# Four transformer layers on one core: seams between layers overlapped, feed-forward copies ahead of the exponentials, the down projection one block to a half-step

## Chip, cores and metric

One NeuronCore of a Trainium2 chip runs one program, all in fp32. The metric is the device time of the program in microseconds (us).

## The reference

Four layers, one behind the other, on x of 4 batches x 512 tokens x 256 features, with 16 heads of 16. Each has a vector `cond` per batch that shifts, scales or gates, and a context of 512 tokens.

```python
# layer 0: norm, shift and scale by cond, rope, self-attention, cross-attention, gelu feed-forward (1024)
x = x + attn(rope(q), rope(k), v) @ sa_out_w.T
x = x + attn(rope(q), rope(k_ctx), v_ctx) @ ca_out_w.T
x = x + (gelu(xn @ ffn_w1.T + ffn_b1) @ ffn_w2.T + ffn_b2)
# layer 1: attention over the context, router over 3 experts, gate
x = x + g * (sum_e(prob_e * expert_e([nx, evidence, cond])) @ out_w + out_b)
# layer 2: as layer 0 without rope, with gates, tanh-gelu
# layer 3: self-attention in windows of 128, rolled by 64, then cross-attention
# over the 16 largest scores of each row, then a swiglu feed-forward
x = x + g_msa * window_attn(...)
x = x + g_mca * topk_attn(...)
x = x + g_mlp * (silu(a) * b @ w_m2 + b_m2)
```

## The kernel before

Each engine has its own program, written out by hand; engines meet only at semaphores (`Progress` objects that count by layer and batch). TensorE (PE) is `pe`, ScalarE (ACT) `act`, VectorE (DVE) `dve`, GpSimd (POOL) `pool`, and SyncE (SP) issues the loads. On each engine instructions run in the order of the program, so the place of a wait decides what stands behind it.

*Layers 0 and 2* are `soft_layer`. Eight phases (batch, self or cross) of 16 steps make one stream of 128 steps. In a step u, PE writes four `first_scores` (queries x keys), from which DVE takes row maxima (`maximum`), and five steps later four `second_scores`, the same scores transposed and shifted by the maxima, which ACT turns into exponentials (`exponential`) and PE multiplies by the values (`products`). Each step has two halves; after the two scores of each kind of a half come the fillers, in `first_half` and `second_half`, chosen by phase p and step c = u % 16: projections, norms, output projections. The feed-forward part of batch FFN_AT[p] lies in a *packed* phase p (3, 4, 7 and 8): eight `up` matmul blocks in steps c = 13 to 15, copied with their bias by ACT (`up_out`), one gelu over all 4096 columns at c = 0 of the next phase, and four `down` blocks, one for each 128 tokens, at c = 1, read by DVE (`ffn_added`). Parts 3, 4 and 7 lie inside the score stream; part 8 lies behind its end, in the drain. `X`, two PSUM banks, carries all fillers in turn.

*Between two layers* stands `prepare(L)` on PE and DVE: matmuls of four columns (cond) with the weights `pw` into shifts and scales (here called modulations, line 1170), matmuls of the same weights into per-batch gates (line 1181), each waiting until DVE has read the one before, then the transposes of the first norm. It waits for `loaded`, three transfers: `pw` (into `stk`), `SV` and `BB` (biases). SV and BB lie in memory that the layer before still reads, so they are issued after its last x (`x_done`); so is `pw` of layer 2.

*Layer 3* is `local_layer` (16 blocks u of four heads, with scores, maxima, exponentials and products in a pipeline as above; projections of the next batch as fillers; `attended(b)` and `project_out(b)` two batches behind) and then `top_layer` (TOP = 4), in which 256 tiles of 128 rows go through DVE's MAX8 and MATCH_REPLACE8 twice; its fillers for batch p + 1 (norm, `queries`, `keys`, `values`) run in tiles 0 to 14 of batch p, and for batch 0 in front of the first tile. `top_layer` begins on PE with a wait for all of local_layer's `out_read`.

## Time and profile before

| | us |
|---|---|
| median of 3 runs (3590.92 to 3594.84) | 3593.96 |
| the profiled execution | 3595.22 |
| its span, first to last instruction | 3593.4 |
| PE / DVE / ACT / POOL busy | 3241.1 / 1968.4 / 1557.9 / 582.5 |
| mean granted TensorE clock | 0.924 of full speed |

Times in the rows count from the start of the span. A granted clock of 1.00 is 2.4 GHz, 0.50 is 1.2 GHz. A matmul in fp32 is recorded as two instructions. An "idle before" is time in which the engine had nothing running; the name behind the arrow is what ended it.

### The profile page before, as it was taken

What the parts mean: (1) busy time and instruction counts of PE and PEld (TensorE: products, weight loads), DVE (VectorE), ACT (ScalarE), POOL (GpSimd) and SP (SyncE); (2) the same over time, 40 slices, a digit from 0 to 9 for tenths busy, and PEclk for the clock granted to TensorE, in tenths of its full rate; (3) what the DMA queues carried; (4) which work ended last, traced back from release to release, by engine and by line L of the source; (5) the groups of instructions that cost most, each with busy time, mean ns of one, the idle gap of its engine ahead of it and who ended that gap; (6) DMA issues with size and microseconds to landing.
All of it is one profiled execution on the core that took longest, in us unless ns stands there. A gap on an engine that the chain in (4) does not pass through costs nothing.

```text
span 3593.4 us, 44733 instructions
## 1 busy us (share of the span) xinstructions
PE 3241.1 (90%) x16744; PEld 1636.4 (46%) x16744; DVE 1968.4 (55%) x4376; ACT 1557.9 (43%) x2634; POOL 582.5 (16%) x524
## 2 busy tenths in 40 slices
PE   7999898998799999799989899877779999999997
PEld 3344444433555555433434443345554544544444
DVE  3566454662112222356645366323338999998983
ACT  2555444553112111145553454413325767665562
POOL 2000000000000000000000000001004447455460
PEclk8999999998799999899999999978879999998798
DMA  2000000000200000200000000020000000000000
GB/s 97 4 9 1 1 1 6 1 1 1 107 6 6 6 0 9 78 1 7 7 1 1 3 4 1 1 108 1 1 1 12 1 7 1 7 1 7 1 1 12
DMA packets 11431, 46.76 MB, mean 13 GB/s; under 512 B 1376, under 2 KB 5728, under 8 KB 9568
## 3 DMA queue, kind: packets, MB, share of 16 engines
q1 hardware_dynamic: 10656, 42.00, 3.1%
q8 instruction: 126, 2.06, 0.2%
q0 software_dynamic: 576, 2.10, 0.2%
q14 instruction: 73, 0.60, 0.1%
HBM read 42.00 MB, written 2.10 MB: 12 GB/s over the span
## 4 chain that ended last, share of the span: by engine, by line
PE 79%; DVE 8%; ACT 7%; issue 3%; another core or an unknown queue 1%; POOL 1%; DMA 1%; SPq 0%; DVEq 0%; POOLq 0%; ACTq 0%
PE S L1298 14%; PE O L1312 7%; PE A L2031 6%; PE S L1825 5%; PE A L1275 3%; PE T L1832 3%; PE T L2041 3%; PE O L1837 3%; ACT pT L772 2%; PE S L1275 2%; PE T L1396 2%; PE T L1406 2%; PE T L1352 2%; PE A L1352 2%; PE A L1406 2%
## 5 line engine op out<-in xcount | busy, mean ns | idle before, releaser
L772 ACT ACTIVATE pT<-S 128x512 f32<-128x512 f32 x1024 | 558.2, 596 | 833.6 <-PE S L1298 832.0
L2229 DVE TENSOR_REDUCE negmax<-S 128x1 f32<-128x512 f32 x512 | 353.5, 690 | 639.5 <-PE A L1275 515.4
L622 POOL TENSOR_TENSOR pn<-probs 128x512 f32<-128x512 f32 x256 | 325.8, 1272 | 376.5 <-ACT probs L1038 360.8
L1298 PE MATMUL S<-W 32*128 32x512 f32 x1024 | 338.7, 653 | 40.0 <-ACT pT L772 39.0
L1298 PE MATMUL S<-stk 32*128 32x512 f32 x1024 | 337.4, 645 | 31.7 <-ACT pT L772 30.6
L2229 DVE TENSOR_REDUCE negmax<-A 128x1 f32<-128x512 f32 x512 | 348.7, 681 | 2.0 <-PE A L1275 1.9
L1275 PE MATMUL S<-stk 32*128 32x512 f32 x512 | 299.7, 666 | 7.2 <-DVE negmax L2229 6.4
L1275 PE MATMUL A<-stk 32*128 32x512 f32 x512 | 301.6, 670 | 0.0
L1275 PE MATMUL A<-W 32*128 32x512 f32 x512 | 290.1, 646 | 0.0
L1275 PE MATMUL S<-W 32*128 32x512 f32 x512 | 289.5, 645 | 0.6 <-DVE negmax L2229 0.5
L1045 ACT ACTIVATE pT<-T 128x512 f32<-128x512 f32 x256 | 152.7, 597 | 149.3 <-PE T L1832 146.9
L1832 PEld LDWEIGHTS T<-ident,pn 128*128 128x128 f32 x1024 | 116.1, 149 | 212.2 <-issue 149.4
L1038 ACT ACTIVATE probs<-tmp,nmax 128x512 f32<-128x512 f32 x256 | 184.2, 720 | 63.1 <-DVE tmp L2556 62.3
L2569 DVE MAX8 top<-S 128x8 f32<-128x512 f32 x256 | 175.7, 686 | 47.1 <-PE S L1825 45.9
L1298 PEld LDWEIGHTS S<-W 32*128 32x128 f32 x1024 | 109.1, 186 | 196.7 <-ACT pT L772 103.4
L1298 PEld LDWEIGHTS S<-stk 32*128 32x128 f32 x1024 | 109.1, 184 | 190.4 <-ACT pT L772 111.1
L548 POOL TENSOR_SCALAR rstd<-mv 128x4 f32<-128x4 f32 x37 | 8.5, 229 | 1084.8 <-DVE mv L2270 938.5
L1832 PE MATMUL T<-ident,pn 128*128 128x128 f32 x1024 | 181.2, 303 | 2.6 <-ACT pT L1045 2.6
L1033 ACT ACTIVATE probs<-S,nmax 128x512 f32<-128x512 f32 x256 | 175.5, 686 | 13.5 <-DVE nmax L2575 7.8
L2577 DVE MAX8 top<-tmp 128x8 f32<-128x512 f32 x256 | 177.9, 695 | 0.0
L1825 PE MATMUL S<-stk,W 32*128 32x512 f32 x256 | 163.1, 720 | 13.8 <-ACT probs L1033 13.2
L2574 DVE MATCH_REPLACE8 tmp<-top,S 128x512 f32<-128x512 f32 x256 | 174.4, 681 | 0.0
...
## 6 DMA issues: line engine op xcount, KB each, us to landing
...
stk<-in_pw SPq DMA_DIRECT2D x2, 1536.0 KB, 6.6
...
```

Of the source, the lines that this page charges most:

```text
L622: pool.tensor_tensor(pn[:, i % 3, :], probs[:, i % 2, :], probs2[:, i % 2, :], ALU.subtract).then_inc(pn_ready.handle, 1)
L772: act.activation(hT[:, i % 8, :], S[i % 2][:, :], ACT.Exp, scale=QSC).then_inc(exp_ready.handle, 1)
L1038: act.activation(probs2[:, i % 2, :], rest[:, 1, i % 2, :], ACT.Exp, bias=nmax[:, c:c + 1], scale=QSC).then_inc(exp_ready.handle, 1)
L1275: mm(F[i % 2][:, :], q[rows(r), g, t * P:(t + 1) * P], k[rows(r), g, :], start=True, stop=True).then_inc(first_psum.handle, 1)
L1298: mm(S[i % 2][:, :], k[rows(r), g, t * P:(t + 1) * P], q[rows(r), g, :], start=True, stop=True).then_inc(second_psum.handle, 1)
L1312: x = mm(O[rows(r), :], vzs[p % 2][:, t, head(G * (gg % 4) + r), :], hT[:, (G * s + r) % 8, :], start=t == 0, stop=t == NT - 1)
L1825: mm(S[i % NS][:, :], q[rows(r), g, t * P:(t + 1) * P], k[rows(r), g // 2, :], start=True, stop=True).then_inc(scores_ready.handle, 1)
L1832: x = pe.transpose(T[0][:, k * P:(k + 1) * P], pn[:, j % 3, k * P:(k + 1) * P], ident[:, :])
L2031: x = mm(A[i % 2][:, :], W[:, o:o + P], comb[k], start=k == 0, stop=k == 3)
L2229: dve.tensor_reduce(negmax[:, gg % 2, t, row:row + 1], F[i % 2][:, :], AX.X, ALU.max, negate=True).then_inc(max_ready.handle, 1)
L2569: step.did(dve.max(tp[:, 0:8], s[:, :]))
L2577: step.did(dve.max(tp[:, 8:16], r1))
```

## The change

- SP issues `pw` on a semaphore of its own, `pw_loaded`, for layer 2 as soon as layer 1's last attention is done. `loaded` counts SV and BB only, and is waited for later on PE, DVE and POOL.
- The modulation matmuls leave `prepare` for a function `modulations`. For layers 1 and 3 PE runs it in the step behind the last up blocks of the layer before, ahead of the first down block; for layers 0 and 2 where it was.
- Gates of layer 2 go by turns into two PSUM banks, so that PE waits for the read of the gate two batches back and not of the last one.
- In packed phases ACT runs each half's two `up_out` ahead of that half's exponentials. Block pairs and half-steps stay the same.
- The down blocks go from (0, 1), (2, 3) in the two halves of c = 1 to one block in each half of c = 1 and 2. DVE's read of the bank (`ffn_read_out`) stands ahead of the maxima of the half behind the block; the rest of `ffn_added` follows in the fillers.
- In packed phases the second pair of the output projection moves from c = 8 to c = 9, DVE's `projected`, `stats` and `spread` half a step to a step later, all to where unpacked phases have them.
- Norm, queries, keys and values of top batch 0 move into local_layer's blocks 12 to 19 (`first_top_*`), with waits that share out the banks X, and are left out of top_layer.

```diff
@@ -244,7 +244,8 @@
         lns = [3, 1, 4, 1, 2]
-        loaded = prog("loaded", [0] * 5, [3] * 4 + [0], unit=16)
+        pw_loaded = prog("pw_loaded", [0] * 5, [1] * 4 + [0], unit=16)
+        loaded = prog("loaded", [0] * 5, [2] * 4 + [0], unit=16)
         w_loaded = prog("w_loaded", [0] * 5, [1] * 4 + [0], unit=16)
...
@@ -433,6 +434,10 @@
+        def gate_bank(L, b, g):
+            return S[1 + (b % 2 if L == 2 else g // 512)]
         def up_at(n):
...
@@ -471,9 +476,10 @@
                     sp.wait_ge(pv_done.handle, pv_done.at(1, B - 1, KC))
+                sp.dma_start(stk[:, 0:pw], ins[f"pw{L}"]).then_inc(pw_loaded.handle, 16)
+                if L == 2:
                     sp.dma_start(W[:, 0:first], ins["w2"][:, 0:first]).then_inc(w_loaded.handle, 16)
                     sp.wait_ge(x_done.handle, x_done.at(1, B - 1, 1))
-                sp.dma_start(stk[:, 0:pw], ins[f"pw{L}"]).then_inc(loaded.handle, 16)
                 if L in (1, 3):
...
@@ -870,18 +876,11 @@
                         ln_out(ln_event(L, p, True), *late_target(L, p))
-                    if c == 14:
-                        if packed(p):
-                            up_out(FFN_AT[p], 0)
-                            up_out(FFN_AT[p], 1)
-                        elif n < NP:
-                            if L == 0:
-                                raw(n, q_psum, q_raw, 2, 0)
-                            else:
-                                queries(n, 0)
-                    if c == 15 and packed(p):
-                        up_out(FFN_AT[p], 4)
-                        up_out(FFN_AT[p], 5)
+                    if c == 14 and not packed(p) and n < NP:
+                        if L == 0:
+                            raw(n, q_psum, q_raw, 2, 0)
...
@@ -902,21 +901,17 @@
                             queries(n, 1)
-                    if c == 14 and packed(p):
-                        up_out(FFN_AT[p], 2)
-                        up_out(FFN_AT[p], 3)
-                    if c == 15:
-                        if packed(p):
-                            up_out(FFN_AT[p], 6)
-                            up_out(FFN_AT[p], 7)
-                        elif n < NP and L == 0:
-                            queries(n, 0)
+                    if c == 15 and not packed(p) and n < NP and L == 0:
+                        queries(n, 0)
                     for half in range(2):
+                        if packed(p) and c in (14, 15):
+                            for j in (4 * (c - 14) + 2 * half, 4 * (c - 14) + 2 * half + 1):
+                                up_out(FFN_AT[p], j)
                         if 0 <= s < STEPS:
...
@@ -994,6 +989,29 @@
+                def first_top_norm():
+                    act.wait_ge(xT_psum.handle, xT_psum.before(TOP, 1))
+                    sc, sh = shift_scale(TOP, 0, 1, 1)
+                    act.activation(xnT[:, 1, :], X[1][:, :], ACT.Identity, bias=sh, scale=sc).then_inc(xT_act.handle, 1)
+                def first_top_queries():
+                    for m in range(2):
+                        act.wait_ge(q_psum.handle, q_psum.before(TOP, m + 1))
+                        for par in range(2):
+                            act.activation(sets[0][0][:, 2 * m + par, :], X[m][:, :], ACT.Identity, bias=biasM[:, bias_at(1, 0, m, par)],
+                                           scale=masks[:, par:par + 1]).then_inc(q_ready.handle, 1)
+                def first_top_keys():
+                    for m in range(2):
+                        act.wait_ge(k_psum.handle, k_psum.before(TOP, m + 1))
+                        act.activation(sets[0][1][:, m, :], X[m][:, :], ACT.Identity, bias=kbias[:, 2 + m:3 + m]).then_inc(k_ready.handle, 1)
+                def first_top_values():
+                    for pair in range(2):
+                        act.wait_ge(v_psum.handle, v_psum.before(TOP, pair + 1))
+                        act.activation(vzs[0][:, 2 * pair:2 * pair + 2, :, 0:D],
+                                       X[pair][:, :].rearrange("p (t h d) -> p t h d", t=2, d=D), ACT.Copy).then_inc(v_out.handle, 1)
...
@@ -1012,11 +1030,19 @@
                                 values(b + 1)
+                            if u == BLOCKS - 1:
+                                first_top_queries()
+                            if u == BLOCKS + 2:
+                                first_top_keys()
+                            if u == BLOCKS + 3:
+                                first_top_values()
                         else:
                                 rolled_out(b + 1)
+                            if u == BLOCKS - 3:
+                                first_top_norm()
...
@@ -1160,9 +1186,9 @@
-            def prepare(L):
-                pe.wait_ge(loaded.handle, loaded.before(L, 3))
+            def modulations(L):
+                pe.wait_ge(pw_loaded.handle, pw_loaded.before(L, 1))
                 cols = MOD[L] * P + GATE[L]
@@ -1170,15 +1196,23 @@
                 x.then_inc(prep_psum.handle, 1)
+            def prepare(L):
+                cols = MOD[L] * P + GATE[L]
                 if GATE[L]:
                 for b in range(B if GATE[L] else 0):
-                    pe.wait_ge(prep_read.handle, prep_read.before(L, b + 1))
+                    if L == 2:
+                        if b >= 2:
+                            pe.wait_ge(prep_read.handle, prep_read.before(L, b))
+                    else:
+                        pe.wait_ge(prep_read.handle, prep_read.before(L, b + 1))
                     lo = MOD[L] * P
                         for k in range(KC):
-                            x = mm(S[1 + g // 512][:, 0:g1_ - g], condB[:, k, b, :],
+                            x = mm(gate_bank(L, b, g)[:, 0:g1_ - g], condB[:, k, b, :],
                                    stk[:, k * cols + lo + g:k * cols + lo + g1_], start=k == 0, stop=k == KC - 1)
...
@@ -1454,9 +1489,8 @@
                     n = p + 1
-                    if c == 1 and packed(p - 1):
-                        down(FFN_AT[p - 1], 0)
-                        down(FFN_AT[p - 1], 1)
+                    if c in (1, 2) and packed(p - 1):
+                        down(FFN_AT[p - 1], 2 * (c - 1))
                     if c == 3 and p >= 0:
...
@@ -1487,9 +1521,8 @@
                     n = p + 1
-                    if c == 1 and packed(p - 1):
-                        down(FFN_AT[p - 1], 2)
-                        down(FFN_AT[p - 1], 3)
+                    if c in (1, 2) and packed(p - 1):
+                        down(FFN_AT[p - 1], 2 * (c - 1) + 1)
...
@@ -1519,9 +1552,7 @@
                         project_out(p - 1, 0)
-                        if packed(p):
-                            project_out(p - 1, 1)
-                    if c == 9 and p >= 1 and not packed(p):
+                    if c == 9 and p >= 1:
                         project_out(p - 1, 1)
...
@@ -1561,6 +1592,9 @@
                                 max_rows(u // NT - 1)
+                            if u == STEPS + SPAN:
+                                pe.wait_ge(exp_ready.handle, exp_ready.before(L, G * STEPS))
+                                modulations(L + 1)
                             first_half(p, c)
...
@@ -1767,8 +1801,10 @@
                         pe.wait_ge(q_ready.handle, q_ready.before(L, 4 * b + 12))
+                    elif b + 2 == B:
+                        pe.wait_ge(q_ready.handle, q_ready.before(TOP, 4))
                     else:
-                        pe.wait_ge(out_read.handle, out_read.before(L, 2 * b))
+                        pe.wait_ge(v_out.handle, v_out.before(TOP, 2))
                     for t in range(NT):
...
@@ -1784,6 +1820,47 @@
                         x.then_inc(out_psum.handle, 1)
+                def first_top_turn():
+                    pe.wait_ge(out_read.handle, out_read.before(L, 4))
+                    for t in range(NT):
+                        pe.wait_ge(xn_ready.handle, xn_ready.before(TOP, t + 1))
+                        for k in range(KC):
+                            x = pe.transpose(X[k][:, t * P:(t + 1) * P], xn[:, t, k * P:(k + 1) * P], ident[:, :])
+                    x.then_inc(xT_psum.handle, 1)
+                def first_top_project(name, src, psum):
+                    for m in range(2):
+                        for k in range(KC):
+                            x = mm(X[m][:, :], w(TOP, name, k, m * P, (m + 1) * P), src[:, k, :], start=k == 0, stop=k == KC - 1)
+                        x.then_inc(psum.handle, 1)
+                def first_top_queries():
+                    pe.wait_ge(w_rest.handle, w_rest.before(3, 1))
+                    pe.wait_ge(xT_dve.handle, xT_dve.before(TOP, 1))
+                    pe.wait_ge(xT_act.handle, xT_act.before(TOP, 1))
+                    first_top_project("q2", xnT, q_psum)
+                def first_top_keys():
+                    pe.wait_ge(out_read.handle, out_read.before(L, 6))
+                    pe.wait_ge(cx_loaded.handle, cx_loaded.at(TOP, 0, 1))
+                    first_top_project("k2", cxT, k_psum)
+                def first_top_values():
+                    pe.wait_ge(k_ready.handle, k_ready.before(TOP, 2))
+                    for pair in range(2):
+                        for t in (2 * pair, 2 * pair + 1):
+                            o = (t % 2) * C
+                            for k in range(KC):
+                                x = mm(X[pair][:, o:o + C], cxT[:, k, t * P:(t + 1) * P], w(TOP, "v2", k), start=k == 0, stop=k == KC - 1)
+                        x.then_inc(v_psum.handle, 1)
+                    pe.wait_ge(v_psum.handle, v_psum.before(TOP, 2))
+                    pe.nop().then_inc(cx_used.handle, 1)
...
@@ -1803,6 +1880,8 @@
                                 queries(b + 1)
+                            if u == BLOCKS - 3:
+                                first_top_turn()
                         else:
@@ -1810,6 +1889,12 @@
                                 values(b + 1)
+                            if u == BLOCKS - 2:
+                                first_top_queries()
+                            if u == BLOCKS + 1:
+                                first_top_keys()
+                            if u == BLOCKS + 2:
+                                first_top_values()
...
@@ -2073,6 +2158,8 @@
             for L in range(LAYERS):
+                if L in (0, 2):
+                    modulations(L)
                 prepare(L)
...
@@ -2116,12 +2203,12 @@
             def prepare(L):
-                dve.wait_ge(loaded.handle, loaded.before(L, 3))
                 if GATE[L]:
                 ln_apply(L, None, 1, lambda t: x_all[:, t, :])
+                dve.wait_ge(loaded.handle, loaded.before(L, 2))
                 dve.wait_ge(prep_psum.handle, prep_psum.before(L, 1))
...
@@ -2308,11 +2395,15 @@
-                def ffn_added(f, t):
-                    x, r, o = x_all[:, f * NT + t, :], res[:, t % 2, :], BCOLS[L]["m2"]
+                def ffn_read_out(f, t):
+                    r, o = res[:, t % 2, :], BCOLS[L]["m2"]
                     dve.wait_ge(ffn_psum.handle, ffn_psum.at(L, f, t + 1))
                     dve.tensor_tensor(r, X[t % 2][:, 0:C], BB[:, o:o + C], ALU.add).then_inc(ffn_read.handle, 1)
+                def ffn_added(f, t):
+                    x, r, o = x_all[:, f * NT + t, :], res[:, t % 2, :], BCOLS[L]["m2"]
                     dve.wait_ge(ffn_read.handle, ffn_read.at(L, f, t + 1))
...
@@ -2342,9 +2433,8 @@
                             spread()
-                        if c == 2:
-                            ffn_added(FFN_AT[p - 1], 2)
-                            ffn_added(FFN_AT[p - 1], 3)
+                        if c in (2, 3):
+                            ffn_added(FFN_AT[p - 1], 2 * (c - 2) + 1)
                         if c == 6 and L == 0 and n < NP:
...
@@ -2359,17 +2449,15 @@
                         projected(p - 1, 0)
+                    if c == 10 and p >= 1:
+                        projected(p - 1, 1)
+                    if c == 11 and late_ln(p):
+                        spread()
                     if packed(p):
-                        if c == 10:
-                            stats(late_source(p))
                         if c == 12 and L == 0 and n < NP:
                     else:
-                        if c == 10 and p >= 1:
-                            projected(p - 1, 1)
-                        if c == 11 and late_ln(p):
-                            spread()
                         if c == 15 and n < NP:
...
@@ -2399,17 +2486,13 @@
                             sines(n, k_turn, k_cos, k_sin, 0, c - 4)
+                    if c == 10 and late_ln(p):
+                        stats(late_source(p))
                     if packed(p):
-                        if c == 9:
-                            projected(p - 1, 1)
-                        if c == 10 and late_ln(p):
-                            spread()
                         if c == 11 and L == 0 and n < NP:
                     else:
-                        if c == 10 and late_ln(p):
-                            stats(late_source(p))
                         if c == 14 and n < NP and early_ln(L, n):
...
@@ -2426,11 +2509,13 @@
-                for u in range(-SPAN, STEPS + SPAN + 3):
+                for u in range(-SPAN, STEPS + SPAN + 4):
                     p, c = u // SPAN, u % SPAN
                     for half in range(2):
+                        if packed(p - 1) and (c, half) in ((1, 1), (2, 0), (2, 1), (3, 0)):
+                            ffn_read_out(FFN_AT[p - 1], 2 * (c - 1) + half - 1)
                         if 0 <= u < STEPS:
...
@@ -2489,6 +2574,18 @@
+                def first_top_applied():
+                    dve.wait_ge(rstd_ready.handle, rstd_ready.before(TOP, 1))
+                    for t in range(NT):
+                        dve.tensor_scalar(xn[:, t, :], x_all[:, t, :], mv[:, t, 0:1], rstd[:, 1, t:t + 1], ALU.subtract, ALU.mult).then_inc(xn_ready.handle, 1)
+                def first_top_norm():
+                    dve.wait_ge(xT_psum.handle, xT_psum.before(TOP, 1))
+                    sc, sh = shift_scale(TOP, 0, 1, 0)
+                    dve.tensor_scalar(xnT[:, 0, :], X[0][:, :], sc, sh, ALU.mult, ALU.add).then_inc(xT_dve.handle, 1)
                 def rolled_out(b):
@@ -2529,6 +2626,8 @@
                                 stats(b + 1)
+                            if u == BLOCKS - 4:
+                                stats(0)
                             if c == 1 and 0 <= b - 2 < B:
@@ -2537,6 +2636,10 @@
                                 applied(b + 1)
+                            if u == BLOCKS - 4:
+                                first_top_applied()
+                            if u == BLOCKS - 3:
+                                first_top_norm()
                             if c == 0 and 0 <= b - 2 < B:
```

## Rows read from the trace of the kernel before

**Rows 1.** The page's first part: busy us, share of the span and instructions.
```profile
PE 3241.1 (90%) x16744; PEld 1636.4 (46%) x16744; DVE 1968.4 (55%) x4376; ACT 1557.9 (43%) x2634; POOL 582.5 (16%) x524
```
**Rows 2.** Waits of PE: waiting group, releaser, us in total, times, longest us.
```profile
PE S L1298 <- ACT pT L772: 69.6, 75, 5.3
PE S L1170 <- DMA BB<-in_bb: 37.5, 4, 12.1
...
PE T L1396 <- ACT hid L825: 16.4, 18, 1.1
...
PE T L1406 <- ACT hid L831: 11.4, 2, 5.7
...
PE T L1406 <- DVE res L2315: 6.9, 4, 1.7
```
**Rows 3.** Timeline (start us, us, what) and DMA issues (KB, us to landing), 0 to 12.
```profile
2.33 0.36 SPq L476 DMA_DIRECT2D stk<-in_pw  x1
...
stk<-in_pw SPq DMA_DIRECT2D x1, 1536.0 KB, 7.2
```
**Rows 4.** Timeline of layer 0's first feed-forward part: up (L1396), down (L1406).
```profile
405.52 1.98 PE L1396 MATMUL T<-probs,W 128*128 128x512 f32 x4 [1.15 <-ACT hid L825]
...
435.41 3.62 PE L1406 MATMUL A<-W,hid 128*128 128x256 f32 x16
...
441.83 3.72 PE L1406 MATMUL T<-W,hid 128*128 128x256 f32 x16 [1.74 <-DVE res L2315]
```
**Rows 5.** Timeline of the seam from layer 0 to layer 1.
```profile
931.31 5.12 PE L1406 MATMUL T<-W,hid 128*128 128x256 f32 x16 [5.71 <-ACT hid L831]
...
947.80 0.33 SPq L485 DMA_DIRECT2D SV<-in_sv  x1
...
952.71 12.11 PE L1170 MATMUL S<-condT,stk 128*128 128x4 f32 x56 [5.92 <-DMA BB<-in_bb]
...
956.69 1.38 DVE L2178 TENSOR_SCALAR xn<-x_all,mv,rstd 128x256 f32<-128x256 f32 x4 [1.58 <-POOL rstd L527]
964.85 0.22 DVE L2126 TENSOR_TENSOR mod<-S,SV 128x56 f32<-128x56 f32 x1 [6.78 <-PE S L1170]
```
**Rows 6.** Windows: length, busy PE, PEld, DVE, ACT, POOL; PEclk; DMA share; GB/s.
```profile
925.70:931.30 5.60, 0.00 (x0) 0.00 (x0) 0.00 (x0) 5.53 (x3) 0.00 (x0) 0.95 0.00 0
...
952.70:964.80 12.10, 12.09 (x56) 12.02 (x56) 3.76 (x13) 0.00 (x0) 1.27 (x2) 0.50 0.86 366
```
**Rows 7.** The chain that ended last, seam from layer 1 to layer 2.
```profile
1463.96 1.10 PE A L1205 x8
...
1466.37 9.51 DMA BB<-in_bb
...
1475.93 7.00 PE S L1170 x32
...
1483.50 3.77 PE S L1181 x4
...
1493.57 1.98 PE S L1181 x4
...
1497.96 1.11 PE A L1205 x8
```
**Rows 8.** Timeline of the seam from layer 2 to layer 3.
```profile
2407.84 10.40 PE L1170 MATMUL S<-condS,stk 128*128 128x4 f32 x48 [8.61 <-DMA BB<-in_bb]
```
**Rows 9.** DMA issues of the whole span: layer 3's BB.
```profile
BB<-in_bb SPq DMA_DIRECT2D x1, 1536.0 KB, 6.6
```
**Rows 10.** Timeline around the start of the top stage, and a window before it.
```profile
2676.24 1.41 DVE L2595 BATCH_NORM_STATS2 st<-x_all 128x6 f32<-128x256 f32 x4 [0.20 <-DVE x_all L2518]
...
2689.35 1.88 PE L1884 MATMUL T<-cx,W 128*128 128x512 f32 x4
...
2701.24 0.70 DVE L2569 MAX8 top<-S 128x8 f32<-128x512 f32 x1
...
2616.00:2631.00 15.00, 9.07 (x136) 7.20 (x132) 8.14 (x14) 3.81 (x8) 0.00 (x0) 0.65 0.01 1
```

26 lines of the change are left out of this document (14 added, 12 removed).

## The prediction

> **What bounds the kernel now.** I read the page's busy times first, then the waits of TensorE (PE), then the timeline around each place the diff touches, and last the chain of waits across the seams. PE is busy for 3241 of 3593 us [rows 1], and behind that number the work is dense: what can be won without removing matmuls is the roughly 350 us in which PE stands. The list of PE's waits says where they are [rows 2]: 69.6 us behind exponentials, 37.5 us behind the bias transfer of four seams, 16.4 us in the up projection behind ScalarE's (ACT's) copies of it, 11.4 us behind the two gelus that nothing covers, 6.9 us in the down projection behind VectorE (DVE). The diff removes no arithmetic. So its worth is the sum of waits that it closes, less what it opens, and the sum is made against the profiled execution's own 3595.2 us (span 3593.4).
>
> **Term 1, the start of layer 0.** PE waited 12.1 us for all three of pw, SV and BB [rows 2]. It now waits for pw alone, issued at 2.33 and landing 7.2 us later, at 9.5 [rows 3]. The modulations, as long as layer 3's 10.4 us [rows 8], are the path there, DVE's norm is shorter. So this is -2.6.
>
> **Term 2, the up projection.** In a packed phase the second, third and fourth block pair wait for ACT, up to 1.15 us, because ACT does two exponentials before it copies [rows 4]. All 18 such waits, 3 in each of 6 feed-forward parts that lie inside the score stream, make the 16.4 [rows 2]. In the new order ACT copies first. Each copy is of a block that PE finished half a step earlier, so ACT does not stand for it, and the exponentials, whose scores PE writes just then, come no later than before. The PE of the next half no longer waits: -16.4. If the wait turned up again behind the exponentials, it would be 0. The two parts in the drain gain nothing, ACT has no exponentials there.
>
> **Term 3, the down projection.** Blocks 2 and 3 waited 1.74 us, 4 times, for DVE, which did two maxima before it read block 0 [rows 2, 4]. Now DVE's read stands before the maxima and block 2 comes half a step later: -6.9. Moving two blocks and one output projection pair into other half-steps has two effects. Half-steps without a filler are bound by the ring score, exponential, score: the 69.6 us less six gelu stalls of up to 5.3 leave about 38 us in 69 waits, 0.56 each [rows 2]. Two downs fill two such halves in 6 parts: -6.7. The output projection fills one more (-0.56 x 6), but in four phases (p = 3 and 4 of both layers) the next queries wait for its read-out, which now stands behind two maxima: no row shows that wait; I price it at 1.15, the wait behind two exponentials [rows 4], between 0 and 1.74, the one behind two maxima [rows 4]: +4.6. Together -5.5, with 0 and -10 as ends (no half gains, or no queries wait). DVE's late norm moves half a step too, as it already stands in unpacked phases.
>
> **Term 4, seam 0 to 1.** Before: BB lands, 12.1 us of modulations, then the addition of the bias at 964.85 [rows 5]. Now the modulations are issued behind the last up block, in front of the first down. The addition then waits only for BB (landed 952.7) and for DVE, whose copy and norm ran from 952.7 to the end of xn at 958.1, 5.4 us, and now start after 947.8: 953.3. That is -11.5. The price: PE stood 5.7 us for the gelu, and now has 12.1 us of work there if the clock is low. While PE was idle the granted clock was still 0.95 over 5.6 us, and it was 0.50 under the modulations, which followed an idle stretch [rows 6]. At the high level such weight-load-bound work takes about half (a gate product is 3.77 us at the one level, 1.98 at the other [rows 7]). So I let 5 us pass at the high level, doing 9 us of the work, and 3.1 remain: 8.1 us, 2.4 more than the gelu. Ends: +0.7 (all high) and +6.4 (all low). Net -9.1. The first down begins at a low clock in either case. *TensorE: Matmul & The Clock Gate* of the Trainium skill (What's actually happening) says that the low clock is the default and activity releases it; if four-column matmuls count as activity, the downs behind them would run at the high level, and that is a rival below. The trace has them at 0.50 throughout [rows 6].
>
> **Term 5, seam 1 to 2.** Before: last transposes of layer 1 until 1465.1, BB lands 1475.9, 7.0 us of modulations, four gate products one behind the other, next norm transposes at 1497.96 [rows 7]. Now pw is there long before (its issue goes from behind x_done to behind the attention of the last batch), and PE runs modulations from 1465.1, 3.9 us at the high level, and two gate products into separate banks, done at 1473.0. BB took 9.5 us with a 1536 KB pw in front of it; layer 3's, a bit larger and with its pw gone, took 6.6 [rows 7, 9]. Scaled to 1408 KB, 6.05: 1472.4. Behind it come the additions to the modulations (0.6, from their end at 1482.9 to 1483.5), the first gate's read (0.8: from 1483.50 to 1493.57 lie 7.8 us of products and three reads), one product of 2.0, and 4.4 from the start of the last one to the LN turn [rows 7]: 1480.2, -17.8. I take -17.3 for a piece at the low clock. If both early products run at 3.77 and the modulations at their 7.0, the turn comes at 1486, -12.
>
> **Term 6, seam 2 to 3.** As term 4: 10.4 us of modulations leave the path [rows 8]. In the gelu's 5.7 us they take 6.3 by the same working: +0.6 (ends 0 and +4.7). Gates stay one behind the other, and the norm (5.4 us) is done before BB lands. Net -9.8.
>
> **Term 7, seam to the top stage.** Before: DVE starts the norm of batch 0 at 2676.24 behind the last output addition, then come turn, queries, keys and values, and the first MAX8 is at 2701.24 [rows 10]. Now only batch 1's norm is left before it (the norm of term 4 without the 0.7 us copy ahead of it, some 4.8 us [rows 5]): 2681.1, -20.1. The moved work goes into the local layer's last blocks: a turn (1.1 us [rows 7]) and three projections of two 1.9 us halves, 3.8 each [rows 10]. Around the first of them PE was busy 9.07 of 15 us at a clock of 0.65 [rows 10], so I let six tenths of the projections count. Step by step: xn (1.4) on DVE in block 12 stands before the copy that the output projection of batch 1 waits for, +1.4; the turn in block 13 now waits for the read-out of that projection, with the scores of the half-step queued behind it, +1.1; queries +2.3; keys and values in the drain, where attended(3) now waits for the values' copy, +4.6; less 1.0 for a PE that cools less: +8.4. Ends 3 (half of it hidden in the idle time) and 14 (nothing hidden). Net -11.7. ACT's four query copies stand in front of exponentials of block 15, which has room.
>
> **Sum.** 2.6 + 16.4 + 6.9 + 5.5 + 9.1 + 17.3 + 9.8 + 11.7 = 79.3. 3595.2 - 79.3 = 3515.9; the median lies 1.3 below the profiled execution: 3514.6, forecast **3515**.
>
> **Rivals.**
> *A, the closed soft-layer waits come back* behind the exponential ring (the pace in halves without a filler speaks for it, the full up blocks of 3.6 us against it): terms 2 and 3 shrink from 28.8 to about 8, 3536. Chance 0.15.
> *B, the local layer does not absorb*: all 14 us of moved work lie on its path, or at the low clock some 25: 3521 to 3531, taken as 3526. For it: the steps there are chains of short waits. Against it: the idle third. Chance 0.17.
> *C, the modulations keep the clock up*: they end 0.7 us behind the gelu in layer 0 and inside it in layer 2, and the first downs take 3.6 and not 5.1 [rows 4, 5]: 1.7 + 0.6 + 2 x 1.5 = 5.3 less, 3510. Against it stands the 0.50. Chance 0.12. *The Clock Gate* page bears on it as said above.
> *D, BB comes no earlier* in seam 1 to 2 because the weights' rest follows on the same queues: 3.5 us less is won, 3518. The skill's *DMA: Bandwidth & Descriptors* (Issuing engines are not separate DMA queues) says that all transfers share 16 engines and interleave, which would make it so; the pw that leaves the queue is as large as BB. Chance 0.08, inside the forecast's range.
> *E, slower*: a copy that stands before the exponentials waits for its own up block, so that ACT holds the scores' ring for 3.6 us in each of 4 halves of 6 parts, 86 us, against 79 won: 3601. It decides from 3.3 us a half. The order against it: every copy belongs to the half before. Chance 0.02.
> The forecast's case (terms as summed, D included) has 0.45, its own range 3505 to 3525. One per cent stays for the rest.
>
> **Range and chances.** 3497 (C with term 3 at its far end and the local layer at 3) to 3546 (A and B together). About 0.2% is what a measurement of this kernel can tell from no change. Faster by over that 0.96, within it 0.02, slower 0.02.
>
> **What would show it.** In the profile after: the line of up matmuls waiting for hid gone, or below 3 us; downs waiting for res gone; modulations of layers 1 and 3 directly behind the last up, 8 and 6 us long; at seam 1 to 2 about 15 us from the last transposes of layer 1 to those of layer 2; first MAX8 of the top stage some 5 us behind the last x_all addition of the local layer. A new wait of next queries for an x_all or res read is term 3's price. The forecast is wrong if the scores' wait for pT grows by more than 10 us, or if the local layer lasts more than 14 us longer.

## The result, and the profile after

The changed kernel took **3488.5 us** (median of 4 runs, 3486.4 to 3489.5), against 3594.4 for the kernel before in the same comparison: ratio 0.971, 95% interval 0.969 to 0.972. Forecast were 3515 us in a range of 3497 to 3546. The direction was right, the size was not: the time lies 26.5 us below the forecast, and below the range.

The profiled execution's span fell from 3593.4 to 3485.8 us, by 107.6. The page's first part shows how it splits:

```profile
PE 3189.2 (91%) x16744; PEld 1601.8 (46%) x16744; DVE 1965.9 (56%) x4376; ACT 1563.6 (45%) x2634; POOL 582.5 (17%) x524
```

PE executes the same 16744 matmuls as in [rows 1], yet its busy time is 51.9 us shorter. Idle time was closed for the other 55.7. The mean granted clock of the two executions is 0.924 and 0.935; with levels of 0.5 and 1.0 (1.2 and 2.4 GHz) that is 3593.4 x 0.076 x 2 = 546 us at the low level before and 3485.8 x 0.065 x 2 = 453 after. The forecast was a sum of waits. It had few terms for the busy time, and that is where it fell short.

The waits of PE after, in the groups that answer to [rows 2], and the new ones:

```profile
PE S L1333 <- ACT pT L778: 64.7, 69, 5.0
...
PE S L1196 <- DMA stk<-in_pw: 10.3, 1, 10.3
PE S L1215 <- DVE mod L2219: 9.3, 1, 9.3
...
PE S L1215 <- DVEq L2221: 7.0, 1, 7.0
...
PE A L2092 <- DMA cx<-in_ctxT: 3.9, 1, 3.9
```

The up and down projections' waits for ACT and DVE are gone, as forecast, and so are four waits of the modulations for BB; what remains of those is the start (10.3) and two waits of the gates, 7.0 and 9.3 us, in which BB is in flight. The wait for pT did not grow. New is one wait of 3.9 us for cx, the context tile of layer 1.

**How the time moved** is read by matching: the same matmul is looked up in both traces, and the change in its start, from one place to the next, is what the stretch between them won. This ledger of the profiled executions, beside the forecast's terms (us):

| stretch | forecast | measured |
|---|---|---|
| Term 1, start | -2.6 | -1.9 |
| Term 2, up projection, six parts | -16.4 | -20.5 |
| Term 3, down projection and output projection, in the stream | -12.4 | -19.9 |
| drain of layer 0 (no term) | 0 | -4.9 |
| Term 4, seam 0 to 1 | -9.1 | -6.2 |
| Term 5, seam 1 to 2 | -17.3 | -16.7 |
| Term 6, seam 2 to 3 | -9.8 | -10.3 |
| Term 7, local layer and seam to the top stage | -11.7 | -21.5 |
| inside the top stage (no term) | 0 | -5.4 |
| sum | -79.3 | -107.3 |

(Term 3's forecast is 6.9 + 5.5; its measured 19.9 is 22.4 won in steps 1 to 4 less 2.5 lost around the output projection. The drain row belongs to it too, as E2 shows.)

The ledger compares one execution with one other, and stretches that no edit touches differ between the traces as well. From its first attention maximum to its last addition on DVE, layer 1 lasts 475.8 us in the kernel before, in the changed one and in E6, and 471.5 to 473.0 in all other traces. The top stage, from its first MAX8 to the end, lasts 884.7 to 891.7 us in the seven traces (before, E1, E2, E3, E5, E6, E7) of kernels whose local layer and top stage are those of before. Differences of this size in one row of a ledger are not yet the work of an edit.

Seam 0 to 1 after, in the timeline; it answers to [rows 5]:

```profile
909.32 6.52 PE L1441 MATMUL T<-W,hid 128*128 128x256 f32 x16
...
927.59 0.43 SPq L492 DMA_DIRECT2D BB<-in_bb  x1
...
931.45 1.38 DVE L2265 TENSOR_SCALAR xn<-x_all,mv,rstd 128x256 f32<-128x256 f32 x4 [1.58 <-POOL rstd L533]
932.75 0.21 DVE L2213 TENSOR_TENSOR mod<-S,SV 128x56 f32<-128x56 f32 x1
...
938.20 1.97 PE L1240 MATMUL A<-ident,xn 128*128 128x128 f32 x8 [0.25 <-DVE gates L2227]
944.08 3.78 PE L2092 MATMUL A<-xnT,W 128*128 128x512 f32 x4 [3.91 <-DMA cx<-in_ctxT]
```

The addition of the bias follows xn at once and no longer a chain of modulations. The turn of the norm comes 32.1 us earlier than before, 9.0 of them won since the first block of this up projection; 2.8 of these are then lost to cx. The windows of the same place answer to [rows 6]:

```profile
900.00:909.00 9.00, 9.00 (x62) 7.52 (x60) 0.00 (x0) 6.35 (x5) 0.00 (x0) 0.96 0.01 2
909.00:915.80 6.80, 6.80 (x20) 5.56 (x20) 0.00 (x0) 0.00 (x0) 0.00 (x0) 0.56 0.00 0
915.80:926.80 11.00, 10.40 (x49) 8.81 (x47) 3.01 (x8) 0.00 (x0) 0.00 (x0) 1.00 0.00 0
926.80:938.20 11.40, 4.03 (x17) 3.72 (x17) 4.95 (x20) 0.00 (x0) 1.27 (x2) 0.58 0.88 337
```

PE was busy throughout the modulations (they begin at 902.62, in the first window), and the clock still fell right behind them, for the first down. The modulations took 6.8 us, not the forecast's 8.1, and the first down 6.5, not 5.1.

Seam 1 to 2 after, PE's timeline, answers to [rows 7]:

```profile
1434.60 1.09 PE L1240 MATMUL A<-ident,xn 128*128 128x128 f32 x8 [1.93 <-DVE res L2897]
1435.53 5.23 PE L1196 MATMUL S<-condS,stk 128*128 128x4 f32 x32
1440.61 8.84 PE L1215 MATMUL S<-stk,pT 128*128 128x512 f32 x16
1449.39 1.94 PE L1231 MATMUL O<-ident,BB 1*128 1x1 f32 x16
1451.87 1.09 PE L1240 MATMUL A<-ident,xn 128*128 128x128 f32 x8 [0.54 <-DVE biasM L2241]
```

From turn to turn 17.3 us, where it was 34.0. DVE's timeline of the same seam:

```profile
1443.79 0.19 DVE L2213 TENSOR_TENSOR mod<-S,SV 128x32 f32<-128x32 f32 x1 [1.88 <-DMA BB<-in_bb]
...
1444.35 0.69 DVE L2227 TENSOR_TENSOR gates<-S,BB 128x512 f32<-128x512 f32 x1 [0.15 <-PE S L1215]
...
1449.50 0.69 DVE L2227 TENSOR_TENSOR gates<-S,BB 128x512 f32<-128x512 f32 x1 [1.02 <-PE S L1215]
```

BB lands while PE is already at the gates. The four gates' matmuls (x16, each matmul recorded twice) run without a gap, and each addition waits for them; BB is no longer what this seam ends on.

The start of the top stage after answers to [rows 10]:

```profile
2587.82 1.99 PE L1821 MATMUL T<-W,atT 128*128 128x256 f32 x8 [0.85 <-DVE atT L2601]
...
2594.38 1.41 DVE L2698 BATCH_NORM_STATS2 st<-x_all 128x6 f32<-128x256 f32 x4 [0.20 <-DVE x_all L2615]
...
2599.08 0.69 DVE L2672 MAX8 top<-S 128x8 f32<-128x512 f32 x1
```

4.7 us lie between the last norm's start and the first MAX8; before it was 25.0.

### The profile page after: what moved, and what is told of

Its sections match the earlier page's. It is cut to its first block, busy times and chain, and to the rows that moved or that the text cites. A ratio compares the mean times of both kernels' runs of the same rounds, so it can differ in the third digit from the quotient of the medians.

```text
span 3485.8 us, 44738 instructions
## 1 busy us (share of the span) xinstructions
PE 3189.2 (91%) x16744; PEld 1601.8 (46%) x16744; DVE 1965.9 (56%) x4376; ACT 1563.6 (45%) x2634; POOL 582.5 (17%) x524
## 4 chain that ended last, share of the span: by engine, by line
PE 80%; DVE 7%; ACT 5%; issue 3%; another core or an unknown queue 2%; POOL 1%; DMA 1%; SPq 0%; DVEq 0%; POOLq 0%; ACTq 0%
PE S L1333 15%; PE O L1347 7%; PE A L2116 6%; PE S L1910 6%; PE T L1917 3%; PE A L1310 3%; PE T L2126 3%; PE O L1922 3%; PE T L1441 2%; PE T L1387 2%; PE S L1310 2%; PE T L1431 2%; ACT pT L778 2%; PE A L1387 2%; PE A L1441 2%
## 5 line engine op out<-in xcount | busy, mean ns | idle before, releaser
L1333 PE MATMUL S<-W 32*128 32x512 f32 x1024 | 331.9, 649 | 36.4 <-ACT pT L778 35.5
L1310 PE MATMUL S<-W 32*128 32x512 f32 x512 | 288.6, 643 | 0.1
L2659 DVE MATCH_REPLACE8 tmp<-top,tmp 128x512 f32<-128x512 f32 x256 | 173.0, 676 | 0.0
## 6 DMA issues: line engine op xcount, KB each, us to landing
W<-in_w SPq DMA_DIRECT2D x1, 3072.0 KB, 13.6
```

The costliest lines, as they stand in the source:

```text
L1310: mm(F[i % 2][:, :], q[rows(r), g, t * P:(t + 1) * P], k[rows(r), g, :], start=True, stop=True).then_inc(first_psum.handle, 1)
L1333: mm(S[i % 2][:, :], k[rows(r), g, t * P:(t + 1) * P], q[rows(r), g, :], start=True, stop=True).then_inc(second_psum.handle, 1)
```

## The experiments

E1 to E5 each take one part of the change alone, so that their sum can be held against the whole. All ratios are against the kernel before in the same comparison.

**E1, ScalarE's copies first.**
```diff
                     for half in range(2):
+                        if packed(p) and c in (14, 15):
+                            for j in (4 * (c - 14) + 2 * half, 4 * (c - 14) + 2 * half + 1):
+                                up_out(FFN_AT[p], j)
                         if 0 <= s < STEPS:
                             exponential(s, 2 * half)
```


> The kernel before with one edit: ScalarE's copies of the up projection stand in front of the exponentials in steps 14 and 15. Theory 1 (the step ledger of the changed kernel is additive): each of the six feed-forward parts inside the score stream gives back about 3.4 us, 20.5 in all, the up blocks' wait for the copies is gone, and the time is about 3574. Theory 2 (as forecast): 16.4 us, the sum of the listed waits for hid, so about 3578. Rival (rival A): the wait comes back behind the exponential ring, TensorE's wait for pT grows by about as much, and the time stays within 5 us of before.


Measured: 3573.9 us, 19.4 less; ratio 0.9941 (0.9924 to 0.9958). The ledger inside the stream gives 20.5, in every part 0.87 in step 14, 1.41 and 0.87 in step 15, and 0.27 in the next step, where the gelu begins earlier. So by the ledger theory 1 holds; the whole time alone, whose interval reaches from 3566 to 3578, does not tell 3574 from 3578, and in this trace layer 1 is 3.1 us shorter and the top stage 3.6 us longer, both unedited. PE's wait for pT fell from 69.6 to 68.0, so the rival, rival A of the prediction, is out.

**E2, the down projection alone.**
```diff
-                    if c == 1 and packed(p - 1):
-                        down(FFN_AT[p - 1], 0)
-                        down(FFN_AT[p - 1], 1)
+                    if c in (1, 2) and packed(p - 1):
+                        down(FFN_AT[p - 1], 2 * (c - 1))
...
+                        if packed(p - 1) and (c, half) in ((1, 1), (2, 0), (2, 1), (3, 0)):
+                            ffn_read_out(FFN_AT[p - 1], 2 * (c - 1) + half - 1)
                         if 0 <= u < STEPS:
                             maximum(u, 2 * half)
```


> The kernel before with the down projection alone changed: four halves of a step, one token block each, VectorE's read of each block in front of the maxima, its additions behind them; output projection, seams and top stage as before. Theory 1 (the step ledger is additive): 22 us in the score stream, 14 of them in the two packed parts of layer 2, whose steps 1 to 3 fall from about 8 to about 5.5 us a half where VectorE was late, and about 5 more in the drain of layer 0, so 3567 to 3572. Theory 2 (as forecast): 6.9 of waits and 6.7 of filled halves, so about 3580. Rival: the scores' wait for pT takes it back and less than 5 us is won.


Measured: 3561.8 us, 31.4 less; ratio 0.9912 (0.9896 to 0.9929). This is faster than both theories, and nearer the first. It is the term that was most undersized, and most of the surplus is clock. The first half of step 3 in phase 4 of layer 2, behind what stands just before it, as windows (columns as in [rows 6]) of the kernel before:

```profile
1904.00:1908.20 4.20, 4.20 (x29) 1.72 (x28) 2.84 (x6) 2.07 (x4) 0.00 (x0) 1.00 0.00 0
1908.20:1916.30 8.10, 7.56 (x30) 2.90 (x28) 5.28 (x13) 1.29 (x3) 0.00 (x0) 0.63 0.01 2
```

and of E2:

```profile
1887.90:1893.00 5.10, 5.10 (x32) 3.65 (x32) 3.85 (x9) 1.08 (x2) 0.00 (x0) 1.00 0.00 0
1893.00:1896.10 3.10, 3.10 (x29) 1.34 (x28) 2.31 (x6) 1.09 (x2) 0.00 (x0) 1.00 0.02 5
```

The half took 8.1 us at a clock of 0.63, and 3.1 at 1.00. No wait in [rows 2] says so: PE's 7.56 us there count as busy. This happens in both such parts of layer 2, 4.9 us each. From the start of phase 8 to the next soft or local layer another 8.3 and 6.5 us are won; 3.0 of the 8.3 lie in layer 1, which is unedited. The rest is clock again. Take the stretch from the last step of transposed scores of layer 0 to the next up projection. PE runs the same matmuls in it, in the kernel before in 27.7 us, busy for 18.33 of them at a clock of 0.64, in E2 in 21.5 us, busy for 12.14 at 0.87. That stretch is 21.5 us in every trace that has the whole of this edit (E2, the changed kernel, E9 to E15) and 27.5 to 27.8 in every other, E6 and E7 with one half each among them. So the 4.9 us of the table's drain row are of this edit. In layer 2 the same stretch falls from 28.5 to 22.3 us in E2, but not in the changed kernel (28.5, at 0.59). The page agrees: PE's busy time is 24.5 us less than before.

**E3, the second output projection one step later.**
```diff
                     if c == 8 and p >= 1:
                         project_out(p - 1, 0)
-                        if packed(p):
-                            project_out(p - 1, 1)
-                    if c == 9 and p >= 1 and not packed(p):
+                    if c == 9 and p >= 1:
                         project_out(p - 1, 1)
```


> The kernel before with the second output projection of packed phases one step later, and VectorE's late norm with it, nothing else. Theory 1 (the step ledger is additive): a loss of about 2.5 us, most of it in phase 4 of layer 2, so about 3597. Theory 2 (as forecast): 3.4 won by a filled half, 4.6 lost by the next queries' wait, 1.2 worse, about 3596. Rival: the move is what lets the down projection run, and alone it is neutral, within 1 us.


Measured: 3594.3 us, 1.1 more; ratio 1.0004 (0.9994 to 1.0013). That cannot be told from no change. The loss that the ledger showed in layer 2 (2.8 us in phase 4 of the changed kernel) is absent here.

**E4, the top stage's first work in the local layer.**
```diff
+                            if u == BLOCKS - 3:
+                                first_top_turn()
...
+                            if u == BLOCKS - 2:
+                                first_top_queries()
+                            if u == BLOCKS + 1:
+                                first_top_keys()
+                            if u == BLOCKS + 2:
+                                first_top_values()
...
```


> The kernel before with the top stage's first norm, queries, keys and values moved into the last blocks of the local layer, nothing else. Theory 1 (as the changed kernel measured): nearly all 20 us of the gap before the first maximum of the top stage are won and the moved work costs under 1 us, so 3573 to 3575, with the top stage as long as before. If the changed kernel's 5 us in the top stage come from this move too, 3568 to 3570. Theory 2 (as forecast): 11.7 won, 3583. Rival B (the local layer does not absorb): 20 won and 14 to 25 lost, 3588 to 3599.


Measured: 3569.4 us, 23.8 less; ratio 0.9932 (0.9916 to 0.9949). Theory 1 holds, rival B is out. The ledger shows the moved work being paid for and paid back: the last maxima of block 13 come 5.0 us later than the entry to the layer would have them, close to the 4.8 that the forecast's first three steps add up to (1.4 + 1.1 + 2.3), those of block 14 only 1.4 later, those of block 15 0.2 earlier. The windows tell why; of the kernel before

```profile
2631.00:2651.00 20.00, 16.08 (x184) 13.37 (x184) 6.66 (x15) 5.55 (x11) 0.00 (x0) 0.58 0.00 1
2651.00:2675.00 24.00, 17.79 (x148) 13.83 (x148) 10.10 (x19) 4.67 (x11) 0.00 (x0) 0.86 0.00 1
```

and of E4

```profile
2631.00:2651.00 20.00, 16.07 (x207) 11.95 (x205) 8.42 (x18) 9.19 (x18) 0.00 (x0) 1.00 0.01 2
2651.00:2675.00 24.00, 19.11 (x163) 13.31 (x162) 10.78 (x22) 6.49 (x12) 2.55 (x2) 0.98 0.07 23
```

**E5, the seams alone** (pw on its own count, modulations in front of the last downs, two gate banks at seam 1 to 2).
```diff
+                            if u == STEPS + SPAN:
+                                pe.wait_ge(exp_ready.handle, exp_ready.before(L, G * STEPS))
+                                modulations(L + 1)
...
```


> The kernel before with the seams alone changed: pw ahead of SV and BB under its own count, modulations in front of the last down, gate banks by batch at seam 1 to 2. Theory 1 (the step ledger is additive): 1.9 at the start, 6.2, 16.7 and 10.3 at the three seams, 35 us in all, about 3558. Theory 2 (as forecast): 2.6 + 9.1 + 17.3 + 9.8 = 38.8, so 3554. Rival: the seams' gain hung on the other parts (a warmer clock at their entry) and is under 30 us here, above 3563.


Measured: 3560.7 us, 35.3 less; ratio 0.9903 (0.9886 to 0.9919). The ledger gives 4.9, 17.1 and 10.4 us at the three seams, near theory 1; the whole time does not tell 3558 from 3554. The five parts add up to 19.4 + 31.4 - 1.1 + 23.8 + 35.3 = 108.8 us, against 105.9 for all at once. Each has an interval of some 6 us (E3 of 3.4), so their sum agrees with the whole only to within some 12 us, an estimate from these intervals. The surplus over the forecast belongs to the down projection (E2) and the local layer (E4).

**E6, VectorE's reads first, TensorE's order as before.**
```diff
                     for half in range(2):
+                        if packed(p - 1) and (c, half) in ((1, 1), (2, 0)):
+                            ffn_read_out(FFN_AT[p - 1], 2 * (c - 1))
+                            ffn_read_out(FFN_AT[p - 1], 2 * (c - 1) + 1)
                         if 0 <= u < STEPS:
                             maximum(u, 2 * half)
```


> The kernel before, TensorE's order unchanged (two token blocks in each of two halves); only VectorE reads blocks 0 and 1, and 2 and 3, in front of the maxima of the half, and adds behind them. Theory 1 (the 31 us of the down projection's run are a closed wait plus the granted clock that the wait had cost): the four waits of 1.74 us go, and the stretch at the low clock in step 3 of the two packed parts of layer 2 goes with them, 4.9 us each, so 7 to 17 us, 3576 to 3586. Theory 2 (as forecast, waits alone): 6.9, so 3586. Rival (all comes from spreading the blocks over four halves): under 3 us.


Measured: 3581.7 us, 14.3 less; ratio 0.9958 (0.9942 to 0.9974). Four times 1.8 us of wait go, and 3.6 us more in step 3 of each of the two parts of layer 2. There TensorE now runs the same matmuls at the high level:

```profile
1899.00:1903.20 4.20, 4.20 (x30) 1.67 (x29) 3.24 (x8) 2.05 (x4) 0.00 (x0) 1.00 0.00 0
1903.20:1907.60 4.40, 4.40 (x25) 1.89 (x25) 4.35 (x11) 1.31 (x3) 0.00 (x0) 1.00 0.02 4
```

So theory 1: closing a wait of 1.74 us was worth up to 5.4 where the clock had fallen behind it; in layer 0, where it had stayed at 1.00, 2.6. Of the 3.6 us, 0.54 are a second wait for DVE, inside the half, that closes too. The runs of this one kernel also lie apart more than others', from 3567.2 us at a mean clock of 0.929 to 3585.3 at 0.923.

**E7, TensorE's blocks spread over four halves, VectorE's reads behind the maxima as before.**
```diff
-                        if c == 2:
-                            ffn_added(FFN_AT[p - 1], 2)
-                            ffn_added(FFN_AT[p - 1], 3)
+                        if c in (2, 3):
+                            ffn_added(FFN_AT[p - 1], 2 * (c - 2) + 1)
```


> The kernel before with the down projection's four token blocks in four halves, but VectorE still reads each block behind the two maxima of its half. Theory 1 (filled halves carry the gain, the waits are then covered by the half between): most of the 31 us of the whole down change, over 20 us, under 3573. Theory 2 (as forecast): 6.7 for filled halves, and the 6.9 of waits goes too, since block 2 now comes a half later than the read of block 0: 13.6, 3580. Rival (VectorE's order is what counts): under 8 us, above 3585.


Measured: 3583.4 us, 12.5 less; ratio 0.9959 (0.9944 to 0.9974): near theory 2's 13.6. But the ledger places it elsewhere: 3.5 from the start of layer 0 to that of layer 2, against 4.4 and 5.5 in the two parts of layer 2 that E6 improves too; a new wait of 4.7 us for res appears. The two halves add up to 14.3 + 12.5 = 26.8, both together give 31.4. The intervals do not tell these apart, but the trace names what only both together have: the 6.2 us in the drain of layer 0 (E2).

**E8, work added and nothing moved.** Twelve matmuls that nobody reads, in the last blocks of the local layer of the kernel before:
```diff
+                def extra(n):
+                    pe.wait_ge(out_read.handle, out_read.before(L, n))
+                    for m in range(2):
+                        for k in range(KC):
+                            mm(X[m][:, :], W[:, k * P:(k + 1) * P], W[:, 0:512], start=k == 0, stop=k == KC - 1)
```


> The kernel before with twelve matmuls of 512 columns added on TensorE in the last blocks of the local layer, four each where the changed kernel has its early queries, keys and values; their results are read by no one, and nothing is moved. Theory 1 (the local layer gives the moved work back because the granted clock stays high over block 15, where it was 0.5 for most of 2619 to 2647 us): with more work the layer ends EARLIER than before, by 2 to 8 us, and the mean granted clock of that stretch rises above 0.8. Theory 2 (TensorE's idle time takes the work, the clock plays no part): the layer ends within 1 us of before and the clock there stays near 0.6. Rival (the forecast's price, six tenths of the projections on the path): 6.9 us later.


Measured: 3586.7 us, **9.2 less with more work** (10.5 us of it, by the 0.87 us that such a matmul took in E12); ratio 0.9975 (0.9965 to 0.9985). The first MAX8 comes 2.3 us earlier than the entry to the layer would have it, the last one 7.4 earlier. Only the 2.3 are won where the work was added. The rest comes in the top stage, where nothing was edited, and why it comes is open: the stage lasts 880.3 us here, and 884.7 to 891.7 in the seven traces named under the ledger. The windows of E8, beside those of the kernel before under E4:

```profile
2631.00:2651.00 20.00, 16.07 (x200) 11.92 (x199) 6.40 (x15) 5.97 (x13) 0.00 (x0) 0.91 0.01 2
2651.00:2675.00 24.00, 19.32 (x156) 12.66 (x154) 11.23 (x21) 3.92 (x8) 0.00 (x0) 0.99 0.00 1
```

Theory 1, for the local layer. Had idle time alone taken the work, the clock would have stayed at 0.58 and the first MAX8 would not have come earlier.

**E9, the changed kernel again**, as a yardstick for E10 to E12.


> The changed kernel once more, so that the next three are compared with it in one call: 3488.5, within 0.2%.


Measured: 3487.6 us; ratio 0.9721 (0.9705 to 0.9737).

**E10, cx first.**
```diff
+                if L == 1:
+                    sp.wait_ge(cx_used.handle, cx_used.at(1, 0, 0))
+                    sp.dma_start(cxT, ins["ctxT"][0:KC].rearrange("k p n -> p k n")).then_inc(cx_loaded.handle, 16)
                 sp.dma_start(W[:, first:WCOLS[L]["end"]], ins[f"w{L}"][:, first:WCOLS[L]["end"]]).then_inc(w_rest.handle, 16)
...
-                with sp.Fori(0, B) as b:
+                with sp.Fori(1 if L == 1 else 0, B) as b:
```


> The changed kernel, with layer 1's first context tile (cx) loaded ahead of the rest of that layer's weights instead of behind them. Theory 1 (the 3.9 us in which TensorE waits for cx at seam 0 to 1 is a transfer queued too late): the wait is gone, the first projection of layer 1 starts 3 to 4 us earlier, 3484 to 3486. Theory 2: the transfer only moves the wait to the weights' rest, which the same projections need, and nothing is won, 3488.


Measured: 3482.4 us, 5.2 less than E9; ratio 0.9702 (0.9686 to 0.9718). From the modulations to the first projection of layer 1 it took 41.5 us in the changed kernel, here 38.6: 2.8 of the 5.2 are the closed wait, and theory 1 holds for those.

**E11, and the output projection back.**
```diff
                         project_out(p - 1, 0)
-                    if c == 9 and p >= 1:
+                        if packed(p):
+                            project_out(p - 1, 1)
+                    if c == 9 and p >= 1 and not packed(p):
                         project_out(p - 1, 1)
```


> The changed kernel with cx loaded first, and with the second output projection of packed phases back beside the first one, as in the kernel before. Theory 1 (the move of the output projection costs 2.5 us in the changed kernel, by the step ledger): 2 to 3 us faster than with cx first alone, 3481 to 3484. Theory 2 (moving it cost 1.1 us alone, and the down projection in four halves needs it): no faster than with cx first alone.


Measured: 3475.8 us; ratio 0.9682 (0.9666 to 0.9698), 6.6 us less than E10. E15 says what the whole time is worth here. The traces show one place: step 12 of phase 4 in layer 2 takes 8.4 us at a clock of 0.59 in the changed kernel, E9 and E10, and 5.3 us at 1.00 with the pair back (E11 to E15), as in the kernel before.

**E12, a filler at two seams**, on E11:
```diff
                             second_half(p, c)
+                for i in range(12):
+                    mm(O[:, :], ident[:, :], hid[:, 0, :], start=True, stop=True)
```


> As the run before, and with twelve matmuls of 512 columns, read by no one, behind the last down projection of layers 0 and 2, where TensorE stands 7 and 9 us for BB: about 6 us of work in idle time. Theory 1 (idle time at a seam lowers the clock for the work behind it: 0.58 and 0.50 over 926.8 to 944 in the changed kernel): the norm's transposes and the first projections of layers 1 and 3 run at the high clock, 3 to 8 us are won, although work is added. Theory 2 (the small gate products behind the filler let the clock fall anyway, as the modulations do): within 2 us. Rival: the filler is late and delays the gates, 2 to 6 us slower.


Measured: 3479.0 us; ratio 0.9692 (0.9676 to 0.9708); mean clock 0.940, the time no better than E11's. Two rows of PE's timeline, and the windows, show both reasons:

```profile
927.60 10.46 PE L1609 MATMUL O<-hid,ident 128*128 128x512 f32 x24
937.90 0.50 PE L1218 MATMUL S<-stk,pT 128*128 128x3 f32 x4
```
```profile
927.60:938.00 10.40, 10.40 (x27) 4.66 (x25) 4.74 (x16) 0.00 (x0) 1.27 (x2) 1.00 0.80 299
938.00:941.50 3.50, 2.51 (x17) 2.17 (x15) 0.64 (x4) 0.00 (x0) 0.00 (x0) 0.86 0.95 408
941.50:951.20 9.70, 8.56 (x17) 4.31 (x18) 0.98 (x2) 2.66 (x3) 0.00 (x0) 0.52 0.27 117
```

Each matmul took 0.87 us and not the 0.5 that I had assumed, so the gates begin late: 33.7 us behind the start of the modulations, against 30.5 in E11. And the low level is not avoided: the first three gates run at the high one, but the transposes and the first projection behind them take 1.97 and 3.78 us, as they do in E11.

**E13, five matmuls instead of twelve.**
```diff
-                for i in range(12):
+                for i in range(5):
```


> As e12_warm, but with five extra matmuls of 512 columns at the two seams instead of twelve: 4.4 us of work by the 0.87 us that each took there, inside the 7 and 12 us in which TensorE stands for BB. Theory 1 (e12_warm lost only because its filler was 4.5 us late): no delay, the gates run at the high clock (0.6 instead of 1.0 us), 2 to 4 us faster than e15_again. Theory 2 (the gates are at the high clock, but the low one falls on the transposes and projections behind them instead): within 2 us.


Measured: 3479.4 us (3472.7 to 3486.3); ratio 0.9693 (0.9677 to 0.9710). Seam 0 to 1, from the modulations' start to the norm's turn: 34.4 us, against 35.6 in E15, of which 0.6 are left when the attention of layer 1 begins. Seam 2 to 3, from the modulations' start to the bias products: 48.4, against 48.3. The whole time is 5.8 us less than E15's and 3.6 more than E11's, two runs of one kernel, and decides nothing; by the seams it is theory 2.

**E14, modulations behind the last down.**
```diff
-                            if u == STEPS + SPAN:
-                                pe.wait_ge(exp_ready.handle, exp_ready.before(L, G * STEPS))
-                                modulations(L + 1)
...
+                pe.wait_ge(exp_ready.handle, exp_ready.before(L, G * STEPS))
+                modulations(L + 1)
```


> As e15_again, but the modulations of layers 1 and 3 stand behind the last down projection instead of in front of the first: the gelu's 5.7 us are uncovered again, and the modulations lie in TensorE's wait for BB. Theory 1 (the modulations cost the first down its clock, 6.5 instead of 3.6 us, and 1.1 us more than the gelu): the downs end 1 to 4 us earlier, BB is issued earlier, and each of the two seams gains up to 2.5 us, so 2 to 5 us faster. Theory 2 (the clock falls behind the idle gelu as well, as in the kernel before, where the first down took 5.1 us): within 1.5 us. Rival: the modulations at the low clock take 12 us, outlast the wait for BB and cost 5 us a seam.


Measured: 3481.4 us; ratio 0.9697 (0.9681 to 0.9713). The gelu's 5.7 us lie bare again, the first down takes 5.3 us instead of 6.5, and from the last up block to the norm's turn it is 34.5 us, against 35.6; at seam 2 to 3 it is the same to 0.1. The whole time again lies between E15's and E11's. By the seams it is theory 2: where the modulations stand hardly matters, as long as they do not stand behind BB.

**E15, E11's kernel again.**


> The kernel of e11_best once more, as the yardstick of this call: 3476, within 0.2%.


Measured: 3485.2 us; ratio 0.9702 (0.9686 to 0.9719), 9.4 us above the same kernel in E11. This bounds what the last comparisons can say: E10 to E15 lie between 3476 and 3485, the changed kernel at 3488, and I claim for them no more than what the matched instructions show: the 2.8 us for cx, and the 3.1 us of the output projection's place in one step of layer 2. What that place costs in the whole is not shown, and without the down edit it cost nothing (E3). Of the 9.4 us between the two runs, 4.0 can be seen in one place. In the drain of layer 2 the same instructions follow the same waits (0.38, 1.17, 0.72, 0.81 and 0.78 us before the same five groups), in E11 as

```profile
2255.70:2268.00 12.30, 8.74 (x49) 4.85 (x48) 2.76 (x5) 3.13 (x6) 0.00 (x0) 1.00 0.00 0
```

and in E15 as

```profile
2259.00:2275.30 16.30, 12.70 (x49) 7.68 (x48) 2.77 (x6) 3.16 (x6) 0.00 (x0) 0.69 0.00 0
```

49 matmul records each, 4.0 us apart in the one kernel from clock alone.

## Why the prediction was wrong

**Term 1** was near in size (1.9 for 2.6), but it is not firm: in E5, which has the same edit, the first turn came 1.4 us earlier, and by step 4 of the stream it was 0.3 us later than before.

**Term 2** had the right mechanism, and its size was off: 20.5 for 16.4. The listed waits were 18 of some 0.9 us, 2.73 a part. Measured are 3.42 a part: the middle step gives 1.41 for a wait of 1.15, and 0.27 comes from a gelu that starts earlier, which the forecast had left out. E1 shows it alone.

**Term 3** is the step that failed most: 12.4 were forecast, and 19.9 in the stream and 4.9 in the drain of layer 0 came. "Blocks 2 and 3 waited 1.74 us, 4 times, for DVE" priced the wait and not what followed it. E6 shows 1.8 a wait, and 3.6 us more each in two of the four places, from the low clock that began behind. "Two downs fill two such halves in 6 parts: -6.7" was in the right region by E7's total, but not where it was placed. That both together would raise the clock of the drain (0.64 to 0.87 over the same matmuls, E2) stood nowhere in it. The price of 4.6 for queries behind a read-out did not come as such: E3 cannot be told from no change, and in the changed kernel 2.5 were lost around the output projection, of which 3.1 lie in one step at a clock of 0.59 (E11) and the others cancel to a small gain. So the net of 5.5 was too low. With its far end of 10 the term reached 6.9 + 10 = 16.9, and 24.8 came, because the ends bounded waits only.

**Term 4** was 2.9 us too good. Its gain at the norm's turn, 9.0, came as forecast (-9.1), by other amounts: modulations shorter by 1.3 than worked out, the first down longer by 1.4. The failing step was that nothing was asked about what stands behind the turn. The addition waits for "BB (landed 952.7) and for DVE", as it said (932.75, right behind xn), but the first projection then waits for cx, the last of four transfers that SP issues there. E10 closes it.
The forecast said "I let 5 us pass at the high level, doing 9 us of the work, and 3.1 remain": the modulations ran at 0.96 for nearly all of their 6.8 us, and the price was paid by the matmuls behind them. The Trainium skill's rule that the low clock is the default and activity releases it (*TensorE: Matmul & The Clock Gate*, What's actually happening) would, read as rival C reads it, have kept the first down at the high level. The trace disagrees with that reading: PE was busy 9.00 of 9.00 us, and the clock was 0.56 over the first down behind them. E14 bounds what this cost: with the gelu's idle time in front instead, the first down took 5.3 us and not 6.5.

**Terms 5 and 6** were right in size, 16.7 for 17.3 and 10.3 for 9.8. In term 5 a step was off, though: BB landed some 8 us behind the last transposes, 7.3 were forecast, and the four gates were no chain behind it: they ran through, and the additions followed. In term 6, E13 and E14 show that the seam hangs on BB and not on where PE's modulations stand.

**Term 7** is the second step that failed. It took 20.1 for the gap, and 20.3 came (25.0 to 4.7). The moved work was priced at +8.4 net of 1.0 for the clock. Measured is -1.2: of the 21.5 won, 20.3 are the gap, so the local layer did not even become longer. The single steps ahead of block 13 were right (4.8 forecast, 5.0 measured); "less 1.0 for a PE that cools less" was the failing size. The clock over 2631 to 2651 us rose from 0.58 to 1.00, and in the ledger the 5.0 us that block 13 had lost are back by the last maximum of block 15. E8, which adds matmuls and moves nothing, shows that added work is enough for it (0.91, and the first MAX8 2.3 us earlier). The rival that would have had it, a cheaper local layer, stood only as an end of the range, 3.

**The top stage** had no term. It gave 5.4 us, and its ledger wanders on the way (102.2 won at the first tile, 93.7 at tile 128, 105.1 at the last), with the same form in E4. Nothing of its loop was edited for later batches. Its low-clock stretches lie elsewhere than before, and why they do is open: no experiment isolates them, and traces of kernels with this stage unedited differ by 7.0 us over it. So the 5.4 us may be luck.

**Rivals.** A and B are out (E1, E4). C said that the clock would stay up for the first downs: it did not (6.5 and 6.7 us). D is out: it would have left 13.8 of term 5, and 16.7 came. E is out: the wait for pT did not grow.

The range failed mainly for one reason. Its low end, 3497, allowed for the clock only at the modulations and the first downs, and by 1.0 us in the local layer; everywhere else it priced busy time as fixed, and that fell by 51.9 us. Terms 3 and 7, with the drain, make 22.2 of the 28.0 us that the ledger won beyond the forecast.
